# First attention of a two-layer block: one score product in two row tiles of 64 rows, and five small moves

## The chip, the cores and the metric

The kernel runs on all 8 cores of one Trainium2 chip. Each core takes 2 of the 16 sequences and works alone on them. The metric is the device time in microseconds of the slowest core. The kernel is launched once.

## What is computed

The reference is a block of two layers on 16 sequences of 512 positions with 128 channels. Cut to what matters here (`norm` is a layer norm without weights):

```python
xn = norm(x)
x  = x + attention0(xn) + gated_ffn0(xn)     # 16 heads, query, key and value of 64 each
xn = norm(x)
x  = x + attention1(xn) + bo + experts1(xn)  # 16 heads of 8, then 8 experts, 2 chosen per token

# attention0, per head h, causal:
att = (q @ k.T) / 64 ; p = softmax(masked(att)) ; y = p @ v ; z += W[h] @ y
```

Products of f32 numbers are made from f16 halves: a = a_hi + a_lo, and a*b is taken as a_hi*b_hi + a_hi*b_lo + a_lo*b_hi.

## The kernel before

**Stages.** A short start loads the inputs and normalises the first sequence. The first attention then runs in 16 units (`Attention0.tensor_units`, `scalar_units`, `vector_units`). One unit is a pair of heads of one sequence: units 0 to 7 belong to the first sequence, 8 to 15 to the second. A head (u, j) is also counted as g = 2u + j. After it come the rest of the feed-forward of the second sequence, the second attention with 8 groups of 4 heads (`Attention1`), and the 16 expert units. The order on each engine is written out by hand, in one list for each engine in `program` and in the `..._units` functions; semaphores tie the lists together.

**One head of the first attention.** PE projects query and key of the head into one PSUM bank (`project_qk`). ACT writes the high halves to `halves[j]` (`qk_high`), DVE the low halves (`qk_low`). The DMA queue of SP then copies them: `query[j]` gets q_hi in rows 0 to 63 and q_lo in rows 64 to 127, `key[j]` gets k (high and low side by side) in both row halves (`move`, 4 DMAs). `scores` multiplies, for each block i of 128 queries, `query[j]` with the high half of the keys and then with their low half: two matmuls over all 128 rows, of (i+1)*128 columns. Blocks are taken in the shares (3), (2, 0), (1), and each share signals `s_ready`. DVE masks a block and finds its maximum (`maxima`, L1027), ACT takes the exponentials and their sums (`exponentials`, L943), DVE inverts the sums (`invert`, L1034), POOL multiplies the four blocks by them (`normalise`, L1041), PE transposes them (`turn`, L852), ACT copies the transposes to SBUF (`copy_turned`, L954), and PE multiplies with the values (`weigh_values`, L864).

**The order in a unit.** PE: scores(u, 0), project_out(u-2), turns of (u-1, 1), project_qk(u+1, 1), scores(u, 1), a piece of other work (`beside`), weigh_values(u-1), turns of (u, 0), project_qk(u+2, 0), project_values(u), another piece. project_qk(u+1, 1) uses the bank that qk_low(u+1, 0) has to read first. weigh_values(u-1) waits for the copies of the turns of (u-1, 1). DVE: maxima(u, 0), qk_low(u+1, 0), the add of unit u-2, invert(u, 0), maxima(u, 1), qk_low(u+1, 1), y_low(u-1), invert(u, 1). ACT: copies of the values, exponentials(u, 0), copies of the turns of (u-1, 1), qk_high(u+1, 1), exponentials(u, 1), y_high(u-1), copies of the turns of (u, 0), qk_high(u+2, 0). project_values(u) waits for y_low(u-1).

**Beside and behind.** The layer norm of the second sequence (`norm0`, batch 1) is made by DVE in small steps between the heads (`STEPS0`). POOL splits weights between its normalisations (`gpsimd_behind`). At the end of the first attention PE turns the last head (`tensor_turn_last`), and DVE finds the first maxima of the second attention (`vector_maxima`), with the products of the feed-forward (`vector_multiply`, L1200) and the last y_low (L1046) between them. PE's first scores of the second attention wait for the third of these products. In the second attention DVE also makes the norm of the second sequence (`norm1`, two steps after each maximum from number 22 on), POOL ends that norm (L653) and then adds the bias `bo` to both sequences in one instruction over 1024 columns (L2012). DVE packs maxima for PE with a cast (L1880) and a subtraction (L1882).

Of the kernel before, what the change touches and what calls it, by code (L numbers as in the profile page):

```python
# [170 lines left out]
def program(nc, c):  # L171
# [6 lines left out]
    with nc.Block() as block:  # L178
# [86 lines left out]
        def _(dve):  # L265
# [34 lines left out]
        def _(pool):  # L300
# [19 lines left out]
def gpsimd_behind(pool, c, g):  # L320
# [392 lines left out]
def exists(unit):  # L713
    return 0 <= unit.number < UNITS


class Attention0:
# [13 lines left out]
    MOVES = 4  # L731

    def __init__(self, nc, c, ctx, memory):
# [3 lines left out]
        def sem(n):  # L737
# [6 lines left out]
        self.key = [sb(f"key{j}", [P, 2, SEQ], F16) for j in range(2)]  # L744
        self.prob = [[sb(f"prob{j}_{i}", [P, (i + 1) * P]) for i in range(NB)] for j in range(2)]
# [12 lines left out]
        self.qk_ready, self.val_ready, self.s_ready, self.pT_ready, self.y_ready, self.z_ready = map(  # L758
            sem, ("qk_ready", "val_ready", "s_ready", "pT_ready", "y_ready", "z_ready"))
# [3 lines left out]
            sem, ("max_done", "lo_done", "sums_inverted", "prob_ready", "y_lo_done", "z_added"))  # L763
        self.first_ready, self.first_hi, self.first_lo = map(sem, ("first_ready", "first_hi", "first_lo"))
# [55 lines left out]
    def scores(self, pe, unit, j):  # L820
# [6 lines left out]
        else:  # L827

            pe.wait_ge(self.moved[j], 16 * self.MOVES * u)
            products = [(self.query[j], self.key[j][:, n]) for n in range(2)]  # L830
        for k, blocks in enumerate(self.SHARE):

            wait(pe, self.exp_done, 3 * (g - 1) + k + 1)
            for i in blocks:
                for n, (query, key) in enumerate(products):
                    mm = pe.matmul(self.place[i], query[:, i * P:(i + 1) * P], key[:, 0:(i + 1) * P],  # L836
                                   start=n == 0, stop=n == len(products) - 1)
            mm.then_inc(self.s_ready, 1)

    def turn(self, pe, unit, j, k):  # L840
        g = 2 * unit.number + j
        bank, keys = self.pT_bank[k], self.TURNS[k]
        pe.wait_ge(self.prob_ready, g + 1)
# [175 lines left out]
    def maxima(self, dve, unit, j):  # L1019
# [3 lines left out]
        for k, blocks in enumerate(self.SHARE):  # L1023
            dve.wait_ge(self.s_ready, 3 * g + k + 1)
# [11 lines left out]
    def normalise(self, pool, g):  # L1036
# [24 lines left out]
    def vector_units(self, dve):  # L1061
        for u in range(UNITS):
# [14 lines left out]
            if exists(unit - 1):  # L1077
                self.y_low(dve, unit - 1)
# [982 lines left out]
```

## Time and profile before

| | us |
|---|---|
| median of 3 runs | 389.52 |
| the 3 runs | 388.27 to 389.57 |
| the profiled execution, whole | 388.47 |
| its span, slowest core (core 3) | 386.5 |
| spans of the 8 cores | 383.1 to 386.5 |

| engine | busy us | share of the span |
|---|---|---|
| PE | 359.0 | 93% |
| ACT | 280.6 | 73% |
| DVE | 262.9 | 68% |
| POOL | 208.2 | 54% |

Busy time of an engine is the union of its instructions. Matmuls are pipelined, and a matmul's record reaches to the end of its pipeline, so that records overlap and a busy PE is not one at its peak. PEld is the loading of a matmul's stationary operand. The mean granted clock of the cores was 0.994 to 1.000 of full speed. The first attention fills the span from about 14 to 184 us, the second from there to about 312 us, the experts the rest.

### The profile page before, as it was taken

The page shows a single profiled execution, that of the slowest core. Times are in us where ns is not written, and L with a number is a line of the kernel's source. Part 1 is how long each engine was busy: PE and PEld are TensorE (multiplying, and loading weights), DVE is VectorE, ACT ScalarE, POOL GpSimd, SP SyncE. Part 2 cuts the span into 40 slices and gives each one's busy share as a digit, 9 for nine tenths or more (in the row PEclk, how much of TensorE's full clock was granted, in tenths as well). Part 3 has the DMA queues.
Part 4 walks back from the last instruction along what each step waited for, and adds up shares of the span by engine and source line. Part 5 has one row for each costly group of instructions (what it writes and reads, how often), then busy time and mean ns, then how long its engine had stood idle before and what let it go on. Part 6 is the DMA issues. An engine that isn't in the chain of part 4 may idle for free.

```text
span 386.5 us, 8353 instructions; the slowest of 8 cores (383.1 to 386.5 us)
## 1 busy us (share of the span) xinstructions
PE 359.0 (93%) x2872; PEld 204.3 (53%) x2872; DVE 262.9 (68%) x732; ACT 280.6 (73%) x638; POOL 208.2 (54%) x313
## 2 busy tenths in 40 slices
PE   7979999999999999997887799999999899999995
PEld 7546666565676667665453142333334226666663
DVE  4787665576676766662789678878887415666666
ACT  1679999998987998998556466776775766556562
POOL 5588889888996673995731637010000004655551
PEclk9999999999999999999999899999999999999999
DMA  5646555543443433330000000000000000000000
GB/s 134 201 106 148 135 136 138 125 98 105 101 108 92 107 79 70 83 81 3 0 2 0 2 0 2 1 0 2 3 0 2 1 2 0 3 2 28 2 2 27
DMA packets 15257, 20.56 MB, mean 53 GB/s; under 512 B 2800, under 2 KB 9200, under 8 KB 15216
## 3 DMA queue, kind: packets, MB, share of 16 engines
q1 hardware_dynamic: 15072, 19.78, 21.3%
q8 instruction: 23, 0.38, 0.4%
q10 hardware_dynamic: 144, 0.26, 0.2%
q14 instruction: 18, 0.15, 0.2%
HBM read 7.71 MB, written 0.52 MB: 21 GB/s over the span
## 4 chain that ended last, share of the span: by engine, by line
PE 71%; DVE 14%; ACT 11%; issue 3%; POOL 1%; DVEq 0%; ACTq 0%; POOLq 0%
PE psum L1126 12%; PE psum L864 9%; PE psum L852 7%; PE psum L1677 7%; PE psum L1651 6%; PE psum L1137 5%; DVE at_neg_max L1865 5%; PE psum L1664 5%; PE psum L836 5%; PE psum L802 3%; ACT at_probT L954 3%; ACT at_prob L943 3%; PE psum L816 2%; DVE psum L1027 2%; PE psum L168 2%
## 5 line engine op out<-in xcount | busy, mean ns | idle before, releaser
L1865 DVE TENSOR_REDUCE at_neg_max<-psum 128x1 f32<-128x512 f32 x128 | 83.5, 685 | 18.9 <-PE psum L1651 18.6
L1041 POOL TENSOR_SCALAR at_prob<-at_prob,at_inv_total 128x128 f32<-128x128 f32 (+3 forms) x128 | 65.7, 531 | 32.9 <-DVE at_inv_total L1034 32.9
L1816 ACT ACTIVATE at_probT<-psum 128x1024 f32<-128x1024 f32 x64 | 62.6, 1022 | 25.7 <-PE psum L1664 25.5
L1027 DVE CUSTOM_DVE_ANT_0 psum<-psum,causal 128x512 f32<-128x512 f32 (+3 forms) x128 | 59.0, 523 | 31.2 <-PE psum L836 31.2
L943 ACT ACTIVATE at_prob<-psum,at_neg_max 128x512 f32<-128x512 f32 (+3 forms) x128 | 67.0, 550 | 11.2 <-DVE at_neg_max L1027 11.2
L1193 POOL TENSOR_TENSOR hidden_lo<-product,hidden_hi 128x512 f16<-128x512 f32 x33 | 37.6, 1158 | 39.1 <-ACT hidden_hi L1182 38.8
L1651 PE MATMUL psum<-keys,qT 128*128 128x512 f16 x128 | 45.3, 387 | 7.4 <-DVE at_neg_max L1865 6.5
L954 ACT ACTIVATE at_probT<-psum 128x512 f32<-128x512 f32 (+3 forms) x128 | 45.7, 454 | 1.1 <-PE psum L852 0.6
L852 PE MATMUL psum<-ident,at_prob 128*128 128x128 f32 x320 | 41.3, 276 | 2.8 <-POOL at_prob L1041 2.8
L1664 PE MATMUL psum<-at_qmT,keys 128*128 128x512 f16 x128 | 38.4, 385 | 4.4 <-ACT at_qmT L1783 2.8
L836 PE MATMUL psum<-at_key,at_query 128*128 128x128 f16 (+7 forms) x256 | 40.9, 299 | 0.3 <-ACT at_prob L943 0.2
L864 PE MATMUL psum<-at_probT,at_val 128*64 128x512 f32 (+3 forms) x256 | 38.0, 439 | 1.4 <-ACT at_probT L954 0.9
L852 PEld LDWEIGHTS psum<-ident,at_prob 128*128 128x128 f32 x320 | 34.4, 141 | 6.0 <-POOL at_prob L1041 3.4
L1651 PEld LDWEIGHTS psum<-keys,qT 128*128 128x128 f16 x128 | 10.7, 97 | 46.3 <-DVE at_neg_max L1865 35.8
L1677 PE MATMUL psum<-at_probT,val 128*32 128x512 f32 x256 | 34.2, 615 | 0.0
L1200 DVE TENSOR_TENSOR product<-act_gate,psum 128x512 f32<-128x512 f32 x35 | 24.0, 687 | 13.4 <-PE psum L1126 8.5
L1163 ACT ACTIVATE act_gate<-psum 128x512 f32<-128x512 f32 x32 | 19.1, 597 | 18.8 <-PE psum L1126 18.6
L836 PEld LDWEIGHTS psum<-at_key,at_query 128*128 128x128 f16 (+1 forms) x256 | 21.6, 98 | 17.6 <-ACT at_prob L943 1.1
L864 PEld LDWEIGHTS psum<-at_probT,at_val 128*64 128x64 f32 x256 | 17.0, 136 | 23.2 <-issue 16.9
L943 ACT ACTIVATION_READ_ACCUMULATOR at_prob<-psum,at_neg_max 128x1 f32 x128 | 28.8, 225 | 0.0
L1880 POOL CAST packed_max<-at_neg_max 128x8 f16<-128x8 f32 x8 | 1.8, 219 | 48.7 <-DVE at_neg_max L1865 48.7
L1126 PE MATMUL psum<-xT_hi,moe_hi 128*128 128x512 f16 x64 | 24.3, 379 | 0.0
(244 smaller groups left out, 786.4 us busy)
## 6 DMA issues: line engine op xcount, KB each, us to landing
at_key<-at_halves SPq DMA_DIRECT2D x60, 128.0 KB, 2.4
at_query<-at_halves SPq DMA_DIRECT2D x60, 64.0 KB, 2.0
loaded_moe<-in_moe SPq DMA_DIRECT2D x4, 512.0 KB, 4.4
loaded_moe_down<-in_moe_down SPq DMA_DIRECT2D x2, 512.0 KB, 4.2
keys<-in_keys SPq DMA_DIRECT2D x4, 256.0 KB, 3.2
loaded_qk<-in_qk SPq DMA_DIRECT2D x3, 256.0 KB, 9.5
loaded_v<-in_v SPq DMA_DIRECT2D x1, 512.0 KB, 3.7
loaded_w<-in_w SPq DMA_DIRECT2D x1, 512.0 KB, 9.4
```

The lines of the kernel that those rows point to most:

```text
L836: mm = pe.matmul(self.place[i], query[:, i * P:(i + 1) * P], key[:, 0:(i + 1) * P], start=n == 0, stop=n == len(products) - 1)
L852: mm = pe.transpose(bank[:, at + (i - kb) * P:at + (i - kb + 1) * P], self.prob[j][i][:, kb * P:(kb + 1) * P], self.c.ident[:, :])
L864: mm = pe.matmul(self.mix_bank[j * DQ:(j + 1) * DQ, kb * P:SEQ], self.val[:, kb, j * DQ:(j + 1) * DQ], self.probT[j][kb][:, :], start=kb = ...
L943: op = act.activation(self.prob[j][i][:, :], self.place[i], ACT.Exp, bias=self.neg_max[j][:, i:i + 1], scale=-1.0, accum_out=self.total[j] ...
L1027: op = dve.tensor_tensor_reduce(out=self.place[i], in0=self.place[i], in1=mask, scale=-1.0, scalar=-MASKED, op0=ALU.add, op1=ALU.min, accu ...
L1041: op = pool.tensor_scalar(prob, prob, self.inv_total[j][:, i:i + 1], 1.0, ALU.mult, ALU.mult)
L1126: mm = pe.matmul(bank, self.weights[w][:, e, m, k * P:(k + 1) * P], x[a], start=n == 0, stop=n == 2)
L1651: pe.matmul(self.max_bank[n % 2], self.qT[:, g, t * P:(t + 1) * P], self.c.keys[:, s, 0, :], start=True, stop=True).then_inc(self.max_scor ...
L1664: mm = pe.matmul(self.s_bank[half][:, n * SEQ:(n + 1) * SEQ], self.c.keys[:, s, 1, key * P:(key + 1) * P], self.qmT[group % 2][:, :], star ...
L1677: mm = pe.matmul(self.y_bank[s * STRIP:(s + 1) * STRIP, :], self.val[:, key, g * GH + s, :], self.probT[group % 2][:, s, key, :], start=ke ...
L1816: act.activation(self.probT[group % 2][:, s, 2 * half:2 * half + 2, :].rearrange("p k t -> p (k t)"), self.s_bank[half], ACT.Exp, scale=RO ...
L1865: dve.tensor_reduce(self.neg_max[group % 2][:, t, s:s + 1], self.max_bank[n % 2], AX_X, ALU.max, negate=True).then_inc(self.max_done, 1)
```

## The change

Nothing of what is computed is left out but the product q_lo*k_lo, which the pair of matmuls before had made as well.

- **Scores, from unit 1 on.** The high half of the keys is multiplied as before, over all 128 rows. The low half is multiplied with q_hi alone, over 64 rows: for blocks 3 and 1 in the row half that holds q_hi in `query[j]`, for blocks 2 and 0 in the other half, where a new buffer `query_again` holds q_hi once more. Blocks 3 and 2 follow each other in different row halves, and so do 0 and 1. The order is high 3, high 2, low 3, low 2, high 0, high 1, low 0, low 1. Each share has its own semaphore. For j = 1 the two halves of `query[j]` change places.
- **Moves.** Five DMAs for each head, not four.
- **DVE's order in a unit.** invert(u, 1) stands ahead of y_low(u-1). In the last unit DVE also normalises the last head there, in place of POOL.
- **Norm steps.** Steps 0 to 2 of the first norm's second sequence go behind maxima(0, 1). In the second attention one step is made after each maximum, not two.
- **DVE after the first attention.** The third product and the last y_low stand ahead of maximum 6.
- **Bias.** It is added by tiles of 128 columns: for the first sequence behind POOL's normalisations 24 and 25, for the second after its strips are copied.

```diff
 # program, vector
             ffn.vector_multiply(dve, 0, 1)
+            ffn.vector_multiply(dve, 0, 2)
+            at0.y_low(dve, at0.last)
             at1.vector_maxima(dve, range(6, at1.AHEAD))
-            at0.y_low(dve, at0.last)
-            ffn.vector_multiply(dve, 0, 2)
             at1.vector(dve)
 # program, gpsimd
             for g in range(2 * UNITS):
-                at0.normalise(pool, g)
+                if g < 2 * UNITS - 1:
+                    at0.normalise(pool, g)
                 gpsimd_behind(pool, c, g)
 # gpsimd_behind
+    elif g == 24:
+        w.wait_constants(pool)
+        at1.add_bias(pool, 0, range(0, 2))
+    elif g == 25:
+        at1.add_bias(pool, 0, range(2, NB))
     elif g == 26:
-        w.wait_constants(pool)
 # Attention0
-    MOVES = 4
+    MOVES = 5
+        self.query_again = sb("query_again", [P, SEQ], F16)
+        self.rows = [(slice(0, DQ), slice(DQ, P)), (slice(DQ, P), slice(0, DQ))]
...
+        pe.wait_ge(self.moved[j], 16 * self.MOVES * u)
+        first, again = self.rows[j]
+        pe.wait_ge(self.exp_done, 3 * (g - 1) + 1)
+        self.key_high(pe, j, 3)
+        pe.wait_ge(self.exp_done, 3 * (g - 1) + 2)
+        self.key_high(pe, j, 2)
+        self.key_low(pe, j, 3, self.query[j], first).then_inc(self.s_ready[0], 1)
+        self.key_low(pe, j, 2, self.query_again, again)
+        self.key_high(pe, j, 0)
+        pe.wait_ge(self.exp_done, 3 * (g - 1) + 3)
+        self.key_high(pe, j, 1)
+        self.key_low(pe, j, 0, self.query_again, again).then_inc(self.s_ready[1], 1)
+        self.key_low(pe, j, 1, self.query[j], first).then_inc(self.s_ready[2], 1)
+
+    def key_high(self, pe, j, i):
+        pe.matmul(self.place[i], self.query[j][:, i * P:(i + 1) * P], self.key[j][:, 0, 0:(i + 1) * P],
+                  start=True, stop=False)
+
+    def key_low(self, pe, j, i, query, rows):
+        return pe.matmul(self.place[i], query[rows, i * P:(i + 1) * P], self.key[j][rows, 1, 0:(i + 1) * P],
+                         start=False, stop=True)
...
 # vector_units
+            self.invert(dve, unit, 1)
+            if unit.number == UNITS - 1:
+                self.normalise(dve, 2 * UNITS - 1)
             if exists(unit - 1):
                 self.y_low(dve, unit - 1)
-            self.invert(dve, unit, 1)
 # move
-            for n in range(2):
-                rows = slice(n * DQ, (n + 1) * DQ)
-                sp.dma_start(self.query[j][rows, :], q[:, n, :]).then_inc(self.moved[j], 16)
+            first, again = self.rows[j]
+            sp.dma_start(self.query_again[again, :], q[:, 0, :]).then_inc(self.moved[j], 16)
+            sp.dma_start(self.query[j][first, :], q[:, 0, :]).then_inc(self.moved[j], 16)
+            sp.dma_start(self.query[j][again, :], q[:, 1, :]).then_inc(self.moved[j], 16)
+            for rows in self.rows[j]:
                 sp.dma_start(self.key[j][rows, :, :], k).then_inc(self.moved[j], 16)
 # Beside
-    STEPS0 = {(0, 1): (0, 1, 2), (0, 3): (3, 4, 5), (1, 0): (6, 7, 8), (1, 3): (9, 10, 11), (2, 0): (12, 13)}
+    STEPS0 = {(0, 2): (0, 1, 2), (0, 3): (3, 4, 5), (1, 0): (6, 7, 8), (1, 3): (9, 10, 11), (2, 0): (12, 13)}
 # Attention1
-    DOWN, NORM, NORM_FROM, NORM_AFTER_EACH = (0, 1), (0, 2), 22, 2
+    DOWN, NORM, NORM_FROM, NORM_AFTER_EACH = (0, 1), (0, 2), 22, 1
+    def add_bias(self, pool, b, tiles):
+        c = self.c
+        pool.wait_ge(c.norm1.normed_ready, NB * (b + 1))
+        for t in tiles:
+            x = c.x[:, b * NB + t, :]
+            op = pool.tensor_tensor(x, x, c.bo[:, :], ALU.add)
+        if tiles.stop == NB:
+            op.then_inc(self.bias_added, 1)
...
 # Attention1.gpsimd
-        pool.wait_ge(c.norm1.normed_ready, NT)
-        pool.tensor_tensor(c.x[:, :, :], c.x[:, :, :],
-                           c.bo[:, :].rearrange("p (a d) -> p a d", a=1).broadcast_to([P, NT, D]), ALU.add
-                           ).then_inc(self.bias_added, 1)
...
             self.copy_strips(pool, b)
+            self.add_bias(pool, b, range(NB))
```

## Rows read from the trace of the kernel before

**Rows 1.** Waits of the whole span: us in total, times, longest us.

```profile
PEld psum L802 <- DVE at_halves L1015: 4.6, 13, 0.4
```

**Rows 2.** Timeline of PE in unit 5: start us, us, operation, count, [idle before].

```profile
65.11 1.25 PE L836 MATMUL psum<-at_key,at_query 128*128 128x512 f16 x8
...
68.91 1.25 PE L836 MATMUL psum<-at_key,at_query 128*128 128x512 f16 x8
```

**Rows 3.** Timeline of PE's weight loads in unit 5.

```profile
68.25 0.10 PEld L802 LDWEIGHTS psum<-xT_hi,QK_hi 128*128 128x128 f16 x1 [0.36 <-DVE at_halves L1015]
...
70.20 0.10 PEld L1297 LDWEIGHTS psum<-xT_hi,ffn_hi 128*128 128x128 f16 x1 [0.32 <-ACT at_probT L954]
```

**Rows 4.** Timeline of DVE in unit 5.

```profile
65.74 0.70 DVE L1027 CUSTOM_DVE_ANT_0 psum<-psum,causal 128x512 f32<-128x512 f32 x1 [2.22 <-PE psum L836]
...
67.51 0.69 DVE L1015 SCALAR_TENSOR_TENSOR at_halves<-psum,at_halves 128x512 f16<-128x512 f32 x1
```

**Rows 5.** Timeline of PE in unit 0: rows*columns of the array, operand shape.

```profile
15.99 0.27 PE L836 MATMUL psum<-at_key,at_halves 64*128 64x256 f16 x1
16.20 0.39 PE L802 MATMUL psum<-xT_hi,QK_hi 128*128 128x512 f16 x1
...
17.28 0.38 PE L802 MATMUL psum<-xT_hi,QK_lo 128*128 128x512 f16 x1
17.60 0.39 PE L836 MATMUL psum<-at_key,at_query 64*128 64x512 f16 x1
```

**Rows 6.** Timeline of PE in the second attention, 217 to 222 us.

```profile
220.76 0.39 PE L1651 MATMUL psum<-keys,qT 128*128 128x512 f16 x1 [1.88 <-DVE at_neg_max L1865]
...
221.42 1.06 PE L1677 MATMUL psum<-at_probT,val 128*32 128x512 f32 x8
```

**Rows 7.** Timeline of SP's DMA issues, moves of head (2, 0): start us, us.

```profile
28.72 0.47 SPq L1093 DMA_DIRECT2D at_query<-at_halves  x1
...
30.48 1.62 SPq L1094 DMA_DIRECT2D at_key<-at_halves  x1
```

**Rows 8.** Timeline of PE, 34.0 to 34.6 us: scores of head (2, 0).

```profile
34.30 0.59 PE L836 MATMUL psum<-at_key,at_query 128*128 128x512 f16 x2
```

**Rows 9.** Timeline of ACT, 164 to 215 us: the last sum of the last head.

```profile
177.67 0.27 ACT L943 ACTIVATION_READ_ACCUMULATOR at_prob<-psum,at_neg_max 128x1 f32 x1
```

**Rows 10.** Timeline of POOL, 178 to 183 us: normalising the last head.

```profile
179.88 2.05 POOL L1041 TENSOR_SCALAR at_prob<-at_prob,at_inv_total 128x128 f32<-128x128 f32 x4 [1.92 <-DVE at_inv_total L1034]
```

**Rows 11.** Timeline of PE, 178 to 183 us.

```profile
179.75 0.23 PE L816 MATMUL psum<-VT_hi,xT_hi 128*128 128x128 f16 x1 [0.18 <-DVE at_yT_lo L1046]
...
181.98 1.20 PE L852 MATMUL psum<-ident,at_prob 128*128 128x128 f32 x9 [0.87 <-POOL at_prob L1041]
```

**Rows 12.** Timeline of DVE at the start: a multiplication by operands of each partition.

```profile
8.81 1.12 DVE L653 TENSOR_SCALAR norm_normed<-x,norm_means,norm_rstd 128x128 f32<-128x128 f32 x4
```

**Rows 13.** Timeline of DVE, 189 to 196.5 us.

```profile
191.81 0.69 DVE L1865 TENSOR_REDUCE at_neg_max<-psum 128x1 f32<-128x512 f32 x1 [0.29 <-PE psum L1651]
192.42 0.68 DVE L1046 TENSOR_TENSOR at_yT_lo<-psum,at_yT_hi 128x512 f16<-128x512 f32 x1
...
195.84 0.68 DVE L1054 SCALAR_TENSOR_TENSOR x<-psum,x 128x512 f32<-128x512 f32 x1
```

**Rows 14.** Timeline of PE, 191 to 194.4 us.

```profile
193.75 0.61 PE L1664 MATMUL psum<-at_qmT,keys 128*128 128x512 f16 x2 [1.54 <-DVE product L1200]
```

**Rows 15.** Timeline of POOL, 188 to 196 us.

```profile
190.40 1.27 POOL L1176 TENSOR_TENSOR act_gate<-product,act_gate 128x512 f32<-128x512 f32 x1
```

**Rows 16.** Timeline of DVE in the second attention, 205 to 212 and 217 to 222 us.

```profile
207.39 0.86 DVE L606 BATCH_NORM_STATS2 norm_stats<-x 128x6 f32<-128x128 f32 x4
...
217.91 1.99 DVE L1880 CAST packed_max<-at_neg_max 128x8 f16<-128x8 f32 x1
```

**Rows 17.** Timeline of POOL, 217 to 222 us.

```profile
216.63 0.79 POOL L653 TENSOR_SCALAR norm_normed<-x,norm_means,norm_rstd 128x128 f32<-128x128 f32 x1
217.51 2.34 POOL L2012 TENSOR_TENSOR x<-x,bo 128x1024 f32<-128x1024 f32 x1
```

More of the change, by code:

```diff
@@ L757, in __init__ @@
                       1: s_bank[2][:, 0:2 * P]}
-        self.qk_ready, self.val_ready, self.s_ready, self.pT_ready, self.y_ready, self.z_ready = map(
-            sem, ("qk_ready", "val_ready", "s_ready", "pT_ready", "y_ready", "z_ready"))
+        self.qk_ready, self.val_ready, self.pT_ready, self.y_ready, self.z_ready = map(
+            sem, ("qk_ready", "val_ready", "pT_ready", "y_ready", "z_ready"))
+        self.s_ready = [sem(f"s_ready{k}") for k in range(len(self.SHARE))]
         self.hi_done, self.exp_done, self.pT_copied, self.val_copied, self.y_hi_done = map(
@@ L826, in scores @@
             products = [(q_hi, k_hi), (q_hi, k_lo), (q_lo, k_hi)]
[L827 to L838, printed above, removed]
+            for k, blocks in enumerate(self.SHARE):
+                wait(pe, self.exp_done, 3 * (g - 1) + k + 1)
+                for i in blocks:
+                    for n, (query, key) in enumerate(products):
+                        mm = pe.matmul(self.place[i], query[:, i * P:(i + 1) * P], key[:, 0:(i + 1) * P],
+                                       start=n == 0, stop=n == len(products) - 1)
+                mm.then_inc(self.s_ready[k], 1)
+            return
+        pe.wait_ge(self.moved[j], 16 * self.MOVES * u)
[17 more added lines that the diff above has]
+                         start=False, stop=True)
     def turn(self, pe, unit, j, k):
@@ L842, in turn @@
         bank, keys = self.pT_bank[k], self.TURNS[k]
-        pe.wait_ge(self.prob_ready, g + 1)
+        if g == 2 * UNITS - 1:
+            pe.wait_ge(self.last_prob_ready, 1)
+        else:
+            pe.wait_ge(self.prob_ready, g + 1)
         wait(pe, self.pT_copied, 3 * (g - 1) + k + 1)
@@ L1034, in invert, with normalise @@
         dve.reciprocal(self.inv_total[j][:, :], self.total[j][:, :]).then_inc(self.sums_inverted, 1)
[L1036 removed]
+    def normalise(self, eng, g):
         j = g % 2
[L1038 removed]
+        eng.wait_ge(self.sums_inverted, g + 1)
         for i in range(NB):
             prob = self.prob[j][i][:, :]
[L1041 to L1042 removed]
+            op = eng.tensor_scalar(prob, prob, self.inv_total[j][:, i:i + 1], 1.0, ALU.mult, ALU.mult)
+        op.then_inc(self.last_prob_ready if g == 2 * UNITS - 1 else self.prob_ready, 1)
     def y_low(self, dve, unit):
@@ L1087, in move @@
             sp.wait_ge(self.lo_done, 2 * u + j - 1)
-            wait(sp, self.s_ready, 3 * (2 * u + j - 1))
+            for ready in self.s_ready:
+                wait(sp, ready, 2 * u + j - 1)
             q, k = self.halves[j][0:DQ, :, :], self.halves[j][DQ:P, :, :]
-            for n in range(2):
-                rows = slice(n * DQ, (n + 1) * DQ)
-                sp.dma_start(self.query[j][rows, :], q[:, n, :]).then_inc(self.moved[j], 16)
+            first, again = self.rows[j]
[3 more added lines that the diff above has]
+            for rows in self.rows[j]:
                 sp.dma_start(self.key[j][rows, :, :], k).then_inc(self.moved[j], 16)
```

8 lines of the change are left out of this document (3 added, 5 removed).

## The prediction

> **What bounds the kernel now.** I read the waits first, then the timelines of one unit of the first attention, then the two seams that the small edits touch. The chain of waits gives PE most of the span, but inside a unit PE is not what the scores hang on. Thirteen times, once in each of units 2 to 14, project_qk(u+1, 1) waits for qk_low of DVE, 0.36 us each [rows 1, 3]. In unit 5 the loop reads so: scores(5, 0) start at 65.11 and DVE, idle for 2.22 us, takes its first maximum at 65.74, 0.63 us later [rows 2, 4]. Its maxima and qk_low (from 67.51) let PE go on at 68.25, 2.51 us after DVE's start; scores(5, 1) start at 68.91; and at 70.20, 4.46 us after DVE's start, PE waits again, now for ACT's copies, which stand behind the exponentials that DVE's maxima release [rows 2 to 4]. From weigh_values to the next scores(u, 0) PE has no scores to do. So a unit is [weigh_values to scores, PE's own pace] plus [scores to DVE's first maximum, 0.63] plus [4.46 of DVE and ACT]. Both score calls lie in the second and third part: PE time saved in them becomes waiting, and only the moment at which the first block is ready counts.
>
> **Scores.** Prices: eight matmuls of 2560 columns take 1.25 us, the last (256 columns) ending 0.27 after its start [rows 2, 5]; so (1.25 - 0.27)/2304 = 0.425 ns a column: 0.218, 0.163, 0.109 and 0.054 us for 512, 384, 256 and 128.
> Going from a 64-row tile to the whole array costs time: a 256-column matmul at 15.99 is followed at 16.20, not at +0.109; and from the whole array to 64 rows a 512-column matmul at 17.28 is followed at 17.60, not at +0.218 [rows 5]. Both are 0.10 over, by rounding 0.09 to 0.11; I take 0.095 for each change.
> The first block (3) was ready after two 512-column matmuls. Now high 2 (0.163) and a change (0.095) stand between them: 0.26 us later. That is on the path, so +0.26 a unit.
> PE's own length: before, 2 x (0.218 + 0.163 + 0.109 + 0.054) = 1.09. Now the high four 0.544, low 3 beside low 2 0.218, low 1 beside low 0 0.109, and four changes 0.38: 1.25, so +0.16 although 512 columns are gone. After scores(u, 1) PE reaches the next wait 2.51 + 0.66 + 1.25 = 4.42 us after DVE's start, just under the 4.46 of ACT [rows 2 to 4]: it stays hidden, and what hides it is ACT's chain.
> That two row tiles run side by side no row shows. The nearest rows are column tiles: eight f32 matmuls of 512 columns take 1.06 us, where nine of 128 columns one after the other take 1.20, which would make 8 x 4 x 0.13 = 4.3 [rows 6, 11]. I take them as side by side. If they are not, 0.163 + 0.054 = 0.22 comes on top, 0.18 of it beyond ACT's 4.46.
> Units: 2 to 14 by the waits, and 15, whose weigh_values has the same chain ahead of it; unit 1 is not among the thirteen, unit 0 is unchanged. 14 x 0.26 = **+3.6**; bounds 14 x 0.163 = 2.3 (no price for a change) and 15 x (0.26 + 0.18) = 6.6.
>
> **The fifth move.** SP issues one DMA more per head, 0.47 us where nothing holds it [rows 7]. In most units the halves are ready long before: qk_low of (6, 0) ends at 68.2, in unit 5, a unit ahead of its scores [rows 4]. Head (2, 0) is the tight one: its moves stand behind the six loads of step 1, its last issue begins at 30.48 and is held until 32.10, and its scores start 2.20 later [rows 7, 8]. The queue comes to it one issue later and makes one more. If the landing needs all of the 2.20, 1.0 is exposed, if the held issue has room for both, nothing; once: **+0.35**. Extra waits of SP on three semaphores hold nothing: those scores are a unit old.
>
> **invert ahead of y_low, steps behind maxima(0, 1).** In units 1 to 14 y_low waits for ACT's y_high, which follows the exponentials that invert needs, so both orders end alike, and the normalised head is not what PE waits for: 0. In unit 0 ACT gets its exponentials earlier, but the steps then stand ahead of qk_low(1, 1), and DVE's sum up to PE's next wait, for that qk_low, is the same: 0, bounds -0.3 to +0.2 (a third of the longest step, 0.86 [rows 16]).
>
> **Last head.** Its sums are ready at 177.94 [rows 9]; POOL began at 179.88, because y_low went first, and took 2.05 [rows 10]. On DVE it can start at 178.2. One operation of 128 columns there takes 0.26, since four end after 1.12 and the last one's record is some 0.34 long [rows 12]; with 0.13 to 0.26 more for each 128 columns further, from half the pace to the pace of the maxima's 512 in 0.69, the four make 1.4 to 1.8. y_low (0.68 [rows 13]) then ends at 180.3 to 180.7, and project_values moves from 179.75 by 0.6 to 1.0. Behind it PE had been idle for 0.87 when the turns began at 181.98 [rows 11]; so they begin at 181.7 to 182.1, some 0.15 less where the records overlap. **-0.25**, bounds +0.1 and -0.5. The Trainium skill, VectorE: DVE Perf Modes (Mode 2x_2P), has an f32 tensor_scalar between SBUF operands at two results a cycle, which would be the 1.4; no row here shows which it is.
>
> **Third product and y_low first.** PE waits until 193.75 for the third product, which stands behind maximum 6 (191.81) and y_low (192.42) [rows 13, 14]. Its gate is ready at 191.67 [rows 15]. Now the product runs at 191.7 and y_low at 192.3; PE's scores come a us earlier, and the matmul of maximum 8 no longer stands behind them. DVE's own work up to the add at 195.84 [rows 13] is the same, so what it gains is its idle time, 0.29 ahead of maximum 6 and about as much ahead of maximum 8. **-0.45**, bounds 0 and -0.6.
>
> **Bias and norm steps.** The cast of 8 columns at 217.91 takes 1.99, and ends with POOL's one bias instruction, 217.51 to 219.85 [rows 16, 17]; an operation of 128 columns takes 0.26 [rows 12]. PE waits 1.88 behind it [rows 6]. So POOL holds DVE, and that is on the path: 1.99 - 0.26 = 1.73 goes with the bias. What is late next: POOL's normalising, 0.79 a tile [rows 17]. One step per maximum ends the steps two maxima later, 2 x 0.69, so that the cast falls among its tiles; it may wait 0 to 0.8, I take 0.4: -1.33. The steps (0.86 the longest [rows 16]) are spread over more maxima, and half of that no longer stands ahead of the next packing: -0.4. Together **-1.75**, bounds -0.5 and -2.2. The new bias tiles: eight of 2.34/8 = 0.3 us, behind two normalisations that POOL has nothing after, and behind the copied strips: 0; a DVE cast that falls on one waits at most 0.3.
>
> **Sum.** +3.6 + 0.35 - 0.25 - 0.45 - 1.75 = **+1.5**. The profiled execution took 388.47 (its span 386.5 and 2.0 around it); it would be 390.0. It is 1.05 under the median of the runs, so I put the median at 389.5 + 1.5 = 391.0. The bounds, all ends together, are 2.3 + 0 - 0.3 - 0.5 - 0.6 - 2.2 = -1.3 and 6.6 + 1.0 + 0.2 + 0.1 - 0.5 = +7.4.
>
> **Rivals.**
> *Faster: PE is the bound of the units.* Mechanism: 30 heads shed 512 columns each, 30 x 0.218 = 6.5 us. It decides from where a change of tiling costs under 0.054 (four of them against 0.218) and the waits of rows 3 are not the end of the path. For it: PE is busy for 93% of the span. Against it: rows 3, and 0.095 in rows 5. With half of it on the path, no later maximum, the move and the seams: 389.5 - 3.25 + 0.35 - 2.45 = 384.2.
> Beside it stands a rule of the Trainium skill, TensorEngine Tiling (Array Packing), Theoretical Speedup: a contraction of 64 or less goes up to twice as fast in two tiles. The same page (Key Properties) says that a change of tiling mode drains the engine; the trace agrees with that, 0.095 each time [rows 5].
> *The two row tiles don't run side by side.* +0.18 in 14 units, 2.5 more: 393.5. For it: no row of two row tiles. Against it: rows 6.
> *The seams don't pay.* The cast meets the normalising of POOL in place of the bias, and the last head's gain goes into y_low: gains of 0.7 in place of 2.45: 392.8. For it: POOL holds DVE in rows 16 and 17, whatever it runs. Against it: its instructions are then three times shorter.
>
> **How the numbers follow.** My case (+0.2 to +3.1, so 389.7 to 392.6) 0.58; PE the bound 0.15; tiles in sequence 0.11; seams empty 0.16. A difference of 0.5%, 1.9 us, is about what a measurement of this kernel can tell from no change: faster is under 387.6, slower over 391.4. My case lies 0.36 in between and 0.22 slower; PE the bound is faster; tiles in sequence slower; seams empty 0.10 slower and 0.06 between. Faster 0.15, same 0.42, slower 0.43. The range 387.9 to 393.7 leaves out most of the first rival and the ends.
>
> **What would show it.** In the profile after: the first maximum 0.89 us after scores start in place of 0.63; the waits of L802 for qk_low still 13, longer by some 0.1; scores 1.25 us of issue; low 3 and low 2 starting within 0.02 us of each other; units longer by 0.26; the cast at 218 under 0.8; the last turn 0.1 to 0.5 earlier relative to weigh_values. I am wrong if the waits of rows 3 vanish, if the maximum comes no later, or if the stretch after 184 us doesn't get shorter.

## The result, and the profile after

The changed kernel takes 392.2 us (median of three executions, 391.9 to 392.2), where the kernel before takes 389.5 in the runs beside it. The ratio of the two, estimated over the executions, is 1.0083, with a 95% interval of 1.0045 to 1.0121 (the two medians alone give 1.0069). It is slower, as was forecast (391.0), and the range 387.9 to 393.7 holds it. The loss is nevertheless about twice the forecast one, 2.7 to 3.2 us (by which runs of the kernel before are taken) against 1.5. Four terms of the sum were wrong in kind or in size; the experiments below separate them.

A time is that of the slowest of eight cores, so two numbers are followed here for each kernel, both over its executions: the span of the **median core**, and that of the **slowest core** of an execution (its median). Whole executions in which a die ran slower are left out of every column. The time is some 2.0 us more than the slowest core's span.

| kernel | median core | slowest core | time | ratio to before (95%) |
|---|---|---|---|---|
| before (26 executions) | 384.2 | 386.9 | 389.0 | 1 |
| changed (3) | 389.35 | 390.3 | 392.2 | 1.0083 (1.0045 to 1.0121) |

The median core lost 5.15 us, the slowest only 3.4. That difference is the first thing to explain, and the profile of the one slowest core, on which the prediction rests, can't show it.

**The units.** TensorE in unit 5 of the changed kernel (columns: start us, us, engine, line, operation, operands, rows*columns of the array, operand shape, count):

```profile
69.64 0.54 PE L861 MATMUL psum<-at_key,at_query 128*128 128x512 f16 x2
70.12 0.39 PE L866 MATMUL psum<-at_key,at_query 64*128 64x512 f16 x1
70.12 0.33 PE L866 MATMUL psum<-at_key,at_query_again 64*128 64x384 f16 x1
70.44 0.34 PE L861 MATMUL psum<-at_key,at_query 128*128 128x128 f16 x2
70.71 0.23 PE L866 MATMUL psum<-at_key,at_query_again 64*128 64x128 f16 x1
70.71 0.28 PE L866 MATMUL psum<-at_key,at_query 64*128 64x256 f16 x1
```

The same unit on VectorE, and TensorE's waits for qk_low over the span (us in total, times, longest us):

```profile
70.54 0.70 DVE L1059 CUSTOM_DVE_ANT_0 psum<-psum,causal 128x512 f32<-128x512 f32 x1 [2.41 <-PE psum L866]
```

```profile
PEld psum L811 <- DVE at_halves L1047: 6.2, 14, 0.8
```

The two low products start at the same hundredth of a us, 70.12: they do run side by side. Each change of tiling costs 0.10: high 3 and high 2 stream for 0.218 + 0.163 and would end their issue at 70.02, and low 3 starts at 70.12; low 3 takes 0.218, and high 0 starts at 70.44 and not at 70.34. The first maximum starts 0.90 after the scores (70.54 - 69.64), where it was 0.63 [rows 2, 4]. And the waits for qk_low are all still there: one of 0.8 in unit 1, and thirteen that share the other 5.4, 0.42 each in place of 0.36 [rows 1].

**Unit 0.** VectorE behind maxima(0, 1), where norm steps 0 to 2 now stand, and then qk_low(1, 1) at L1047:

```profile
21.52 0.87 DVE L611 BATCH_NORM_STATS2 norm_stats<-x 128x6 f32<-128x128 f32 x4
...
22.81 1.07 DVE L620 TENSOR_SCALAR norm_means<-norm_means 128x4 f32<-128x4 f32 x1
...
23.86 0.60 DVE L622 TENSOR_SCALAR norm_t<-norm_t 128x4 f32<-128x4 f32 x1
24.37 0.68 DVE L1047 SCALAR_TENSOR_TENSOR at_halves<-psum,at_halves 128x512 f16<-128x512 f32 x1
```

GpSimd at that time:

```profile
22.69 1.15 POOL L555 TENSOR_TENSOR W_lo<-loaded_w,W_hi 128x512 f16<-128x512 f32 x1
23.82 0.61 POOL L550 TENSOR_SCALAR W_hi<-loaded_w 128x512 f16<-128x512 f32 x1
```

Operations of four columns, 0.15 to 0.2 where nothing is beside them, take 1.07 and 0.60, and end with GpSimd's instruction. The steps stand for 2.85 us (21.52 to 24.37) ahead of qk_low. TensorE waits for that, first on core 1 and then on core 7 of the same execution:

```profile
25.19 0.58 PE L811 MATMUL psum<-xT_hi,QK_hi 128*128 128x512 f16 x1 [1.80 <-DVE at_halves L1047]
25.57 0.63 PE L811 MATMUL psum<-xT_lo,QK_hi 128*128 128x512 f16 x1
```

```profile
25.22 0.38 PE L811 MATMUL psum<-xT_hi,QK_hi 128*128 128x512 f16 x1 [1.80 <-DVE at_halves L1047]
25.43 0.38 PE L811 MATMUL psum<-xT_lo,QK_hi 128*128 128x512 f16 x1
```

The stretches of core 1 and of core 7 behind that wait (columns: window, us, busy us and count of each engine, granted TensorE clock, DMA share, GB/s):

```profile
25.00:28.00 3.00, 2.81 (x9) 0.82 (x9) 0.59 (x6) 1.09 (x2) 2.30 (x5) 0.52 0.30 66
```

```profile
25.00:28.00 3.00, 2.16 (x12) 0.89 (x13) 1.80 (x10) 1.48 (x3) 2.27 (x5) 1.00 0.30 66
```

After the same wait of 1.80, core 1 was granted 0.52 of full speed, the lower level of 1.2 GHz for nearly the whole stretch, and core 7 all of it. Five of the eight cores show such a stretch there, cores 3, 4 and 7 do not. On cores 0, 1 and 6 the clock fell in the course of the wait of 1.80. On cores 2 and 5 it had fallen earlier, by 22.1, behind a wait of 0.9 for GpSimd that every core of both kernels has there; on core 2 the ten transposes behind it take 2.21, where they take 1.31 at the full clock:

```profile
21.80 2.21 PE L884 MATMUL psum<-ident,at_prob 128*128 128x128 f32 x10 [0.91 <-POOL at_prob L1073]
```

From the first maximum of head 0 to that of head 2 the five take 11.7 us, the three 10.5, and cores of the kernel before 9.06.

**The second attention.** The prediction took its largest gain from core 3 of the kernel before: a cast held for 1.99 [rows 16, 17]. Core 0 of that same execution, on VectorE and on GpSimd:

```profile
217.11 0.19 DVE L1880 CAST packed_max<-at_neg_max 128x8 f16<-128x8 f32 x1
```

```profile
218.37 2.36 POOL L2012 TENSOR_TENSOR x<-x,bo 128x1024 f32<-128x1024 f32 x1
```

There the cast comes 1.26 us before the bias and takes 0.19. The other six cores are like core 0. What set core 3 apart lies a few us earlier; first core 3, then core 0, in the same window:

```profile
214.00:216.00 2.00, 2.00 (x10) 0.20 (x8) 0.69 (x1) 1.02 (x1) 1.89 (x4) 0.52 0.03 8
```

```profile
214.00:216.00 2.00, 1.96 (x12) 0.27 (x10) 1.37 (x3) 1.54 (x2) 1.63 (x6) 1.00 0.00 0
```

TensorE of core 3 had 0.52 of its clock, behind a wait of 1.06 for a maximum that all eight cores have:

```profile
210.82 0.39 PE L1651 MATMUL psum<-keys,qT 128*128 128x512 f16 x1 [1.06 <-DVE at_neg_max L1865]
```

So its maxima and its cast came late and fell into the bias. Between maxima 24 and 32 of the second attention core 3 took 9.93 us, each other core 6.5. No core of the changed kernel does that. The same cast on its slowest core takes 0.19, and the eight cores agree to within 0.1 us from the first maximum of head 31 to the end:

```profile
223.46 0.19 DVE L1917 CAST packed_max<-at_neg_max 128x8 f16<-128x8 f32 x1
```

### The profile page after: what moved, and what is told of

The parts are those of the page before. It is cut to its first block, busy times and chain, and to the rows that moved or that the text cites. A ratio compares the mean times of both kernels' runs of the same rounds, so it can differ in the third digit from the quotient of the medians.

```text
span 390.3 us, 8421 instructions; the slowest of 8 cores (388.7 to 390.3 us)
## 1 busy us (share of the span) xinstructions
PE 363.7 (93%) x2872; PEld 197.5 (51%) x2872; DVE 263.1 (67%) x736; ACT 281.8 (72%) x638; POOL 207.0 (53%) x316
## 4 chain that ended last, share of the span: by engine, by line
PE 63%; DVE 20%; ACT 7%; issue 3%; DMA 2%; SPq 2%; POOL 1%; DVEq 0%; ACTq 0%
PE psum L1163 11%; PE psum L896 7%; PE psum L1714 6%; DVE psum L1059 5%; PE psum L1688 5%; PE psum L1174 5%; DVE at_neg_max L1902 5%; PE psum L1701 5%; PE psum L811 5%; PE psum L884 4%; PE psum L861 4%; PE psum L866 3%; ACT at_prob L975 3%; PE psum L825 2%; DVE at_halves L1047 2%
## 5 line engine op out<-in xcount | busy, mean ns | idle before, releaser
L1073 POOL TENSOR_SCALAR at_prob<-at_prob,at_inv_total 128x128 f32<-128x128 f32 (+1 forms) x124 | 63.6, 531 | 36.4 <-DVE at_inv_total L1066 36.4
L975 ACT ACTIVATE at_prob<-psum,at_neg_max 128x512 f32<-128x512 f32 (+3 forms) x128 | 66.4, 526 | 14.2 <-DVE at_neg_max L1059 14.0
L1688 PEld LDWEIGHTS psum<-keys,qT 128*128 128x128 f16 x128 | 10.7, 97 | 44.8 <-DVE at_neg_max L1902 34.6
L861 PE MATMUL psum<-at_key,at_query 128*128 128x512 f16 (+1 forms) x120 | 27.2, 308 | 0.8 <-DMA at_key<-at_halves 0.7
L975 ACT ACTIVATION_READ_ACCUMULATOR at_prob<-psum,at_neg_max 128x1 f32 x128 | 25.6, 200 | 0.0
L1163 PE MATMUL psum<-xT_lo,moe_hi 128*128 128x512 f16 x64 | 24.3, 379 | 0.0
```

The source lines that it names most:

```text
L975: op = act.activation(self.prob[j][i][:, :], self.place[i], ACT.Exp, bias=self.neg_max[j][:, i:i + 1], scale=-1.0, accum_out=self.total[j] ...
L1073: op = eng.tensor_scalar(prob, prob, self.inv_total[j][:, i:i + 1], 1.0, ALU.mult, ALU.mult)
L1163: mm = pe.matmul(bank, self.weights[w][:, e, m, k * P:(k + 1) * P], x[a], start=n == 0, stop=n == 2)
L1688: pe.matmul(self.max_bank[n % 2], self.qT[:, g, t * P:(t + 1) * P], self.c.keys[:, s, 0, :], start=True, stop=True).then_inc(self.max_scor ...
```

## The experiments

**The kernel before, once more.** No edit.

> The kernel before, unchanged, for the spans of its cores run by run. In the profiled execution seven cores took 383.1 to 385.6 us and core 3, the slowest, 386.5; core 3 alone had a stretch at 212 to 216 us with its matmuls at half pace (0.63 in place of 0.38) and behind it the cast held for 1.99. Theory (accident): in each execution another core or two are 2 to 4 us longer, by a slow stretch at one of the places where TensorE waits over a us, and the median of the runs, 389.5, is the ordinary core's 384 + 2.0 + such a stretch. Rival (rule): it is core 3 each time and always at the cast. Ratio to before: 1.000, within 0.3%.

Measured: 1.0001 (0.9970 to 1.0033). The cores of its profiled execution:

```profile
core 2: 389.8 us, clock 0.987
core 3: 387.1 us, clock 0.991
...
core 5: 387.4 us, clock 0.995
```

The five others took 383.5 to 384.8. On cores 2, 3 and 5 the matmuls from 213 us on were at half pace, and the cast was held for 2.05, 2.00 and 1.99, each by a bias instruction that had begun 0.3 to 0.4 earlier. In 18 of 26 executions the slowest core was more than 2 us over the median core, and not the same one each time. So neither expectation was quite right: which core it hits is chance, but the place recurs, and the time carries it (2.7 us, slowest over median). There is a second such place, at the start; the next run shows it.

**Norm steps back.** The changed kernel with one line as before:

```diff
-    STEPS0 = {(0, 2): (0, 1, 2), (0, 3): (3, 4, 5), ...
+    STEPS0 = {(0, 1): (0, 1, 2), (0, 3): (3, 4, 5), ...
```

> The changed kernel with norm steps 0 to 2 of the second sequence back ahead of maxima(0, 1). Theory (the moved steps stand ahead of qk_low(1, 1), are stretched beside GpSimd's splits to 2.85 us from 1.66, TensorE waits 1.80 and on some cores runs at half clock behind it): from the first maximum of head 0 to that of head 2 the stretch goes from 10.5 to 11.7 back to 9.1 to 9.4 on all cores, no core has slow matmuls at 25 us, the ordinary span goes from 389.4 to about 387.5 and the median from 392.2 to 389.5 to 390.2. Rival (unit 0 and 1 are longer because of the row tiles and the fifth move, not of the steps): that stretch stays above 10.3 and the median at 391.8 to 392.5.

Measured: head 0 to head 2 in 9.3 on six cores (9.65 and 10.1 on the two whose unit 1 waited for its moves), the full clock at 25 us on all; so the moved steps were what lengthened unit 0. The median core went from 389.35 to 388.4, only half of the gain expected. The rest was given back at once: from head 2 to head 5 the mean of the cores rose from 14.9 to 15.5, because the scores of head (2, 0) now came earlier than the moves that they need. The time did not follow, 392.1 and 1.0068 (1.0045 to 1.0091): one core or another still came in late. In the profiled execution that was core 6, whose first maximum began at 18.2 us, 2 us after those of most cores and ahead of everything that the change touches. Its trace tells why:

```profile
10.49 1.10 PE L669 MATMUL psum<-ident,norm_normed 128*128 128x128 f32 x4 [1.38 <-DVE norm_normed L658]
...
12.95 0.63 PE L804 MATMUL psum<-xT_lo,QK_hi 128*64 128x512 f16 x1
```

TensorE waits 1.38 for the first normalised tiles, and the projections behind it run at half pace, 0.63 in place of 0.38, until 15.9. Seven of the 96 profiled cores of the twelve executions with a trace start like this, core 2 of the kernel before among them. Those seven waited 1.23 to 1.78 there, the 89 others 1.20 or less.

**Without the fifth move.** The kernel of the run above, and

```diff
-    MOVES = 5
+    MOVES = 4
-            sp.dma_start(self.query_again[again, :], q[:, 0, :]).then_inc(self.moved[j], 16)
-        self.key_low(pe, j, 2, self.query_again, again)
+        self.key_low(pe, j, 2, self.query[j], again)          # and for block 0 alike
```

> The changed kernel with norm steps 0 to 2 back (as in the run before it) and without the fifth move: the low products of blocks 2 and 0 read the row half that holds q_lo, so that q_hi*k_lo is left out for these two blocks; tiling, order and columns of the matmuls stay. Theory (the scores of head (2, 0) and its neighbours wait for the fifth move): from the first maximum of head 2 to that of head 5 the stretch goes from 15.1 to 15.9 (mean 15.5) to about 14.05 + 3 x 0.26 = 14.8, all the rest stays (heads 5 to 30 in 136.05), the median core 388.4 to 387.7. Rival (the moves have room, the waits there come from another load): that stretch stays at 15.5.

Measured: head 2 to head 5 in 14.2 to 15.1 (mean 14.6 where it was 15.5), heads 5 to 30 in 136.05 as before, median core 387.6, time 390.8, ratio 1.0050 (1.0022 to 1.0077). The scores of head (2, 0) on core 0, with five moves and then with four:

```profile
36.13 0.55 PE L861 MATMUL psum<-at_key,at_query 128*128 128x512 f16 x2 [1.27 <-DMA at_key<-at_halves]
```

```profile
34.46 0.54 PE L860 MATMUL psum<-at_key,at_query 128*128 128x512 f16 x2
```

With the fifth move all eight cores wait for the copy of the keys there, 0.6 to 1.45 us on TensorE; without it four wait 0.2 to 0.6 and four not at all. The move costs the median core 0.8 in this pair of kernels. In the changed kernel, where the moved steps already make these scores late, heads 2 to 5 took 14.9, only 0.3 more than here; how the 1.75 of steps and move together divide depends on which is taken out first, and only one order was run.

**Low 3 second.** The changed kernel with the same eight matmuls in another order:

```diff
         self.key_high(pe, j, 3)
-        self.key_high(pe, j, 2)
         self.key_low(pe, j, 3, self.query[j], first).then_inc(self.s_ready[0], 1)
-        self.key_low(pe, j, 2, self.query_again, again)
+        self.key_low(pe, j, 2, self.query_again, again, True)   # starts the sum of block 2
+        self.key_high(pe, j, 2, False)                          # ends it
         self.key_high(pe, j, 0)
```

> The changed kernel with another order of the eight score matmuls: high 3, low 3 beside low 2, high 2, high 0, high 1, low 0 beside low 1, with as many changes of tiling and as many columns. Theory (only the moment at which block 3 is ready counts): the first maximum starts 0.73 us after the scores in place of 0.89, the 25 heads from head 5 to head 30 take 136.06 - 13 x 0.163 = 133.9 us, the median goes from 392.2 to about 389.9. Rival (TensorE's length of the scores, or its four changes of tiling, is what a unit pays for): that stretch stays at 136.0 and the median at 392.2 within 0.5.

Measured: on core 5, TensorE and VectorE in unit 5:

```profile
70.33 0.38 PE L861 MATMUL psum<-at_key,at_query 128*128 128x512 f16 x1
70.65 0.39 PE L866 MATMUL psum<-at_key,at_query 64*128 64x512 f16 x1
```

```profile
71.07 0.70 DVE L1059 CUSTOM_DVE_ANT_0 psum<-psum,causal 128x512 f32<-128x512 f32 x1 [2.40 <-PE psum L866]
```

The maximum starts 0.74 after the scores, heads 5 to 30 take 134.0 (133.9 to 134.3), the median core 387.3, 2.05 less than in the changed kernel; the time is 390.7, ratio 1.0046 (1.0026 to 1.0067). Neither TensorE's length nor the number of changes of tiling was touched. What a unit pays for is the moment at which its first block is ready. This kernel has the moved norm steps too, with the wait of 1.80 or what a slow stretch left of it on all eight cores; two of them show the slow stretch there, where the changed kernel had five.

**The small block first.** The kernel before, with one line of its own:

```diff
-    SHARE = ((3,), (2, 0), (1,))
+    SHARE = ((1,), (3,), (2, 0))
```

> The kernel before with its blocks in the shares (1), (3), (2, 0): the block of 256 columns first. Theory (a unit costs what the first block's readiness costs): the first maximum starts 0.41 us after the scores in place of 0.63 (two matmuls of 256 columns, not 512), VectorE then waits 0.06 for block 3, so a unit is 0.16 to 0.22 shorter; the 13 units from one second-head to the next (132.77 us for 25 heads) take 129.9 to 130.7, the median core goes from 384.2 to 381.3 to 382.1. Rival (ScalarE's exponentials end no earlier, as their first is now the small one): units as before, 384.2. Other rival (TensorE's length is the bound): units as before too, and the waits for qk_low longer by 0.2.

Measured: 384.6 us, ratio 0.9898 (0.9862 to 0.9934), median core 380.9; the 25 heads take 129.8 in place of 132.8. Unit 5 of it on TensorE, its weight loads, VectorE and ScalarE:

```profile
67.14 1.25 PE L836 MATMUL psum<-at_key,at_query 128*128 128x256 f16 x8
```

```profile
70.11 0.10 PEld L802 LDWEIGHTS psum<-xT_hi,QK_hi 128*128 128x128 f16 x1 [0.19 <-DVE at_halves L1015]
```

```profile
67.56 0.43 DVE L1027 CUSTOM_DVE_ANT_0 psum<-psum,causal 128x256 f32<-128x256 f32 x1 [2.01 <-PE psum L836]
67.91 0.14 DVE L1027 DVE_READ_ACCUMULATOR2_ANT at_neg_max<- 128x1 f32 x1
67.99 0.70 DVE L1027 CUSTOM_DVE_ANT_0 psum<-psum,causal 128x512 f32<-128x512 f32 x1
```

```profile
68.31 0.48 ACT L943 ACTIVATE at_prob<-psum,at_neg_max 128x256 f32<-128x256 f32 x1
...
70.52 1.42 ACT L954 ACTIVATE at_probT<-psum 128x512 f32<-128x512 f32 x4
```

The first maximum starts 0.42 after the scores. Block 3 is ready by the time that it is wanted (67.99, right behind the first), and ScalarE starts its exponentials 1.17 after the scores where it was 1.49. In the kernel before they started here, with the scores at 65.11:

```profile
66.60 0.69 ACT L943 ACTIVATE at_prob<-psum,at_neg_max 128x512 f32<-128x512 f32 x1 [0.20 <-DVE at_neg_max L1027]
```

TensorE computes what it computed before, in the same 1.25 us, and the kernel is 1% faster. The gain of 0.23 a unit is a little over the upper end expected.

**The small edits alone.** The kernel before with the last head on VectorE, invert ahead of y_low, the third product first, one norm step a maximum, and the bias by tiles; scores, moves and steps 0 to 2 as before.

> The kernel before with everything of the change but the scores, the fifth move and the moved norm steps 0 to 2: invert ahead of y_low, last head on VectorE, third product first, one norm step a maximum, bias by tiles. Theory: heads 5 to 30 take 132.8 us again, from the first maximum of head 31 to the end 207.8 (208.4 on ordinary cores before, 211.8 on core 3), so an ordinary core takes 383.3; with the bias no longer over the cast the slowest core is 384 to 386 and the median 386 to 388, ratio 0.991 to 0.997. Rival (the seams gain nothing but by accident, slow stretches come elsewhere as often): 388.5 to 389.6, ratio 0.998 to 1.001. A second rival (the small edits cost in the units: invert ahead of y_low): heads 5 to 30 over 133.5.

Measured: 386.4 us, ratio 0.9940 (0.9912 to 0.9969). The median core gained 0.5 (383.7), the slowest core 2.4 (384.5); in none of 56 core spans was a core over 2 us longer than the median. Heads 5 to 30 stay at 132.8. Which edit took the long cores away, the next two tell.

**The bias alone, and the norm steps alone.**

```diff
# bias alone: gpsimd_behind and Attention1.gpsimd as in the change; two steps after each maximum
# steps alone:
-    DOWN, NORM, NORM_FROM, NORM_AFTER_EACH = (0, 1), (0, 2), 22, 2
+    DOWN, NORM, NORM_FROM, NORM_AFTER_EACH = (0, 1), (0, 2), 22, 1
```

> The kernel before with nothing but the bias added by tiles (two norm steps after each maximum, as before). In 18 of the 26 runs of the kernel before in the call ahead of this the slowest core was more than 2 us over the median core; median of the slowest 386.9, of all cores 384.2. Theory (the cast held by the long bias instruction makes some 2 of the 3.4 us that such a core loses, the slow stretch of TensorE the other 1.4): slow stretches at 212 us still come, the cast behind takes under 0.8, such cores lose 1.3 to 2, slowest core 385.4 to 386.2, median time 387.4 to 388.2, ratio 0.996 to 0.998. Rival (the slow stretch makes it all): slowest core 386.9 as before, ratio 1.000. Median core the same 384.2 by both.

> The kernel before with nothing but one norm step after each maximum in the second attention in place of two; bias in one instruction. Theory (TensorE's wait of 1.2 us behind the doubled steps at 211 us is what the slow stretch follows; with the steps apart the longest wait there is 0.7): no slow stretch at 212 us on any core. Where the cast then falls is open: ahead of the bias instruction, or inside it on all cores. If ahead: median core 384.1 and slowest 385.0, median time 386.9, ratio 0.994 to 0.996. If inside: each core pays up to 1.7, median core 385.5 to 385.9, time 387.4 to 388.5. Rival (the slow stretch has nothing to do with that wait): as many cores with it as before, 12 of 88, and a time of 389.

Measured: bias alone 387.8, ratio 0.9964 (0.9943 to 0.9984), median core 384.2 as before, slowest 385.8. Core 2 of its profiled execution still has the slow stretch, on TensorE, and behind it the cast on VectorE:

```profile
214.91 0.63 PE L1655 MATMUL psum<-keys,qT 128*128 128x512 f16 x1
```

```profile
218.77 0.19 DVE L1884 CAST packed_max<-at_neg_max 128x8 f16<-128x8 f32 x1
```

That core lost 1.64 between maxima 24 and 32 in place of 3.43. Norm steps alone: 387.4, ratio 0.9955 (0.9935 to 0.9975), median core 383.9, slowest 385.4. No core had a slow stretch at 212 us; TensorE's wait there is shorter, and the cast comes before the bias (core 0: TensorE, VectorE, GpSimd):

```profile
211.33 0.39 PE L1651 MATMUL psum<-keys,qT 128*128 128x512 f16 x1 [0.86 <-DVE at_neg_max L1865]
```

```profile
216.78 0.18 DVE L1880 CAST packed_max<-at_neg_max 128x8 f16<-128x8 f32 x1
```

```profile
219.52 2.35 POOL L2012 TENSOR_TENSOR x<-x,bo 128x1024 f32<-128x1024 f32 x1
```

On the same core of the kernel before that wait is 1.06, so the steps also bring maximum 24 forward by 0.2 on every core. Over all profiled executions, the kernels with two steps after a maximum show the slow stretch at 213 us on 5 of 32 cores, those with one step on 0 of 64. Either edit breaks the chain of the two events, the steps at its first link and the bias at its second; they overlap and don't add.

**Two versions that beat both kernels.** The small edits and the small block first; and the same with the norm steps later:

```diff
-    STEPS0 = {(0, 1): (0, 1, 2), (0, 3): (3, 4, 5), (1, 0): (6, 7, 8), (1, 3): (9, 10, 11), (2, 0): (12, 13)}
+    STEPS0 = {(0, 4): (0, 1, 2), (1, 0): (3, 4, 5), (1, 3): (6, 7, 8), (1, 4): (9, 10, 11), (2, 0): (12, 13)}
```

> The two gains together: the small edits without the moved norm steps 0 to 2 (median core 383.7, slowest 0.8 over it) and the shares (1), (3), (2, 0) in the scores of before (median core 380.9). Theory (they lie in different stretches and add): heads 5 to 30 in 129.8 us, from head 31 to the end 207.6, median core 380.4, slowest 381.2 to 381.8, time 383.2 to 383.8, ratio 0.984 to 0.987 against a before of 389.1. Rival (the last head on VectorE meets the new order of the shares and its gain is gone): median core 380.9, time 383.9 to 384.5.

> The run before it with norm steps 0 to 2 behind the end of unit 0 (after its last invert), 3 to 5 ahead of invert(1, 0), 6 to 11 in the later half of unit 1: none stands ahead of maxima(0, 1) or qk_low(1, 1). Theory (in unit 0 the steps stand on VectorE ahead of what TensorE waits for): heads 0 to 5 take 22.3 to 22.9 us in place of 23.2, median core 380.0, time 382.8 to 383.5. Rival (unit 0 hangs on GpSimd's splits and normalising, and the steps then delay maxima(1, 0) or are stretched beside the splits as in the changed kernel): 23.2 or more, time as the run before it or up to 1.2 longer.

Measured: 383.8, ratio 0.9870 (0.9846 to 0.9895), median core 380.65, so the two gains nearly add (3.55, where 3.3 and 0.5 make 3.8); and 382.4, ratio 0.9830 (0.9801 to 0.9859), median core 379.6, slowest 380.5. With the steps behind the last invert of unit 0, VectorE comes to qk_low(1, 1) and only then to the steps:

```profile
21.82 0.69 DVE L1024 SCALAR_TENSOR_TENSOR at_halves<-psum,at_halves 128x512 f16<-128x512 f32 x1
23.05 0.18 DVE L1043 RECIPROCAL at_inv_total<-at_total 128x4 f32<-128x4 f32 x1 [0.54 <-ACT at_prob L952]
23.14 0.84 DVE L611 BATCH_NORM_STATS2 norm_stats<-x 128x6 f32<-128x128 f32 x4
```

Heads 0 to 5 take 22.4 us, 0.8 less than in the kernel before. This kernel is 1.7% faster than the kernel before and 2.5% faster than the changed one (382.4 to 392.2), without a row tile in units 1 to 15.

## Why the prediction came out

- **Scores, +3.6: right, by its own steps.** 0.27 later for the first block (0.26 forecast), 0.10 a change of tiling (0.095), low products side by side, the waits for qk_low kept and longer by 0.06 (0.1). Heads 5 to 30 grew by 3.28 us (132.77 to 136.05), about 0.25 in each of 13 units. The kernel without the fifth move and the one with the small edits alone differ in the scores only: 387.6 and 383.7 on the median core, so all units together cost 3.9. TensorE reached its next piece of work 4.46 us after VectorE's start (75.00 in unit 5), 4.42 forecast. So the slack of 0.04 behind ScalarE's chain is gone, and the two end together: ScalarE's last copy ends at 74.95. The rival with TensorE as the bound had said that shed columns shorten the units; they grew, and the order with low 3 second and the one with the small block first changed no column and moved the units by 0.16 and 0.23, so that rival falls. The Trainium skill, TensorEngine Tiling (Array Packing), Key Properties, says that different tiles can run their matmuls in parallel. The trace agrees (both at 70.12). It saved nothing here, since the first block's readiness, not TensorE's length, sets the unit.
- **Fifth move, +0.35: right in place, too small.** The scores of head (2, 0) wait for the keys; with the norm steps back in place it measures 0.8. The mis-sized value is the third of the bound of 1.0 that was taken for it: each of the eight cores waited there, 0.6 to 1.45.
- **Norm steps behind maxima(0, 1), 0: wrong.** The step that failed is "DVE's sum up to PE's next wait ... is the same". It holds only if the steps last as long there as where they stood. They took 1.66 before and 2.85 behind the maxima, where GpSimd splits weights: heads 0 to 2 went from 9.06 to 10.5 on the cores at full clock, of which 0.27 stays when the steps are back (9.33). On five cores a stretch at half the clock added another 1.2; on three of them it came with the wait of 1.80, on two it had begun before. The bound, +0.2, was far too tight; the term is +0.95 on the median core, with part of it hidden by the moves that are late anyway.
- **Last head, -0.25: right.** Four operations took 1.28 on VectorE (2.05 on GpSimd [rows 10]), and the second attention began 0.24 earlier behind head 31 in the kernel with the small edits alone. The prediction's 1.4 to 1.8 belongs to 0.065 to 0.13 for each 128 columns more (4 x 0.26 and six such steps), not to the 0.13 to 0.26 that it states; the trace has 0.066. The 1.4 that the Trainium skill, VectorE: DVE Perf Modes (Mode 2x_2P), led to is the nearer end; the trace bears it out with 1.28.
- **Third product and y_low, -0.45: wrong, it gained nothing.** From maximum 0 to maximum 24 the stretch shrank by 0.19 on every core (24.57 to 24.38), but it does so as much with the norm steps alone, where this order is untouched. The step that failed is "so what it gains is its idle time". TensorE's wait did shrink, from 1.54 [rows 14] to 0.56, and maximum 8 comes 0.5 earlier behind maximum 0. The packing behind it gives the 0.5 back, as it now runs into GpSimd, and maximum 9 begins 10.93 us behind maximum 0 in both orders. TensorE after that wait in the changed kernel; the cast of the kernel before (core 3); the cast and GpSimd in the changed one:

```profile
200.13 0.59 PE L1701 MATMUL psum<-at_qmT,keys 128*128 128x512 f16 x2 [0.56 <-ACT at_qmT L1820]
```

```profile
195.22 0.17 DVE L1880 CAST packed_max<-at_neg_max 128x4 f16<-128x4 f32 x1
```

```profile
202.08 0.65 DVE L1917 CAST packed_max<-at_neg_max 128x4 f16<-128x4 f32 x1
```

```profile
201.54 1.16 POOL L1230 TENSOR_TENSOR hidden_lo<-product,hidden_hi 128x512 f16<-128x512 f32 x1
```

- **Bias and norm steps, -1.75: right in its sum, wrong in its kind.** The step that failed is "So POOL holds DVE, and that is on the path": it is, but only on a core that TensorE's clock has first made late. On an ordinary core the bias gained nothing (384.2 and 384.2), the steps 0.2 to 0.3. What the two took away is the excess of the slowest core, 2.7 us before and 0.95 after, and 2.7 - 0.95 = 1.75. That the number is the same is luck: a trace of one core in one execution had been read as what all cores do at all times. Nor is the 0.95 firm, as it comes from three executions; the kernels with the steps back and without the fifth move, which have the same two edits, still show 1.7 and 1.3.
- **The sum.** Median core, taken apart kernel by kernel in the order that was run: +3.9 (scores), +0.8 (move), +0.95 (steps), -0.5 (small edits), which add up to the measured +5.15 by construction. The slowest core lost 1.75 less, 3.4, and the medians of the times differ by 2.7 to 3.2. So the forecast of +1.5 was about half of the loss. It missed the steps, the third product and half of the move, all in the same direction; the wide range and not the terms holds the result.

Open: why the lower clock meets some cores and not others after a like wait, and why the first normalised tiles keep TensorE waiting longer on those seven cores. No run here tells either.

## What to carry to other kernels

Where engines hand work to each other in a loop, ask when the first piece of a product is ready for its reader, not how long the product is: a narrower last matmul that had to stand behind other work cost 0.26 a unit here, and the narrowest block moved to the front gained 0.23 without touching the arithmetic. Before a row of the slowest core becomes a term of a sum, look at the same row on another core of the same execution: what only one shows is not what all pay, and its removal helps the slowest core, not all. Small VectorE steps are only as cheap as what GpSimd runs beside them, so moving them means pricing them at the new place.

## What was not expected of the hardware

- An operation of 4 or 8 columns on VectorE, 0.15 to 0.2 by itself, took 0.60 to 0.65, 1.07 and 1.99 to 2.05 where it ran into a GpSimd instruction of 0.61, 1.15 and 2.34, and ended with it. The maxima of the second attention, which read PSUM, kept their 0.69 beside GpSimd's normalising.
- TensorE fell to half its clock on some cores behind waits of 0.9 (two of eight in the changed kernel), of 1.06 (one core of eight, and three of eight in the next execution), of 1.23 to 1.78 at the start and of 1.80 (three of eight), and stayed there for between 3 and 7 us. One such stretch costs a core about 0.85 us (9.91 in place of 9.06 for heads 0 to 2 of the kernel before), 1.2, 1.6, or 2 at the start, by its place. In ten of the twelve profiled executions on eight cores at least one core has one, so a kernel's time carries it even where the median core does not.
